# A DLRM tower: two batch tiles turned in square blocks on VectorE, repack copies dealt anew, third layer moved

### What does this kernel compute?

```python
e = jnp.stack([tbl_f[ids[:, f]] for f in 39 fields], axis=1)      # 512 x 39 x 64, f32
gram = jnp.einsum('bfd,bgd->bfg', e, e)
row, col = jnp.triu_indices(39, k=1)
z = gram[:, row, col]                                             # 512 x 741
h = jnp.concatenate([z, dense_ctx], axis=1)                       # 512 x 757
h = jnp.maximum(h @ W_top1 + b_top1, 0.0)                         # 757 -> 512
h = jnp.maximum(h @ W_top2 + b_top2, 0.0)                         # 512 -> 256
y = h @ W_top3                                                    # 256 -> 1
```

### What does the change do?

Tiles 2 and 3 are no longer turned on TensorE. VectorE turns them in blocks of 32 by 32, straight from the gathered rows to embT, eight instructions per group of fields. Six matmuls on zeros ("fill") stand on TensorE where the last turns of tile 2 stood. The first ids are loaded first on SyncE's queue, the next on ScalarE's, and for the first two fields the comparison comes before the subtractions. GpSimd no longer repacks half of tile 0: SyncE issues all twelve copies of it, and of tiles 1 and 2 nine, while ScalarE issues the other three between the activations of layer 1. The third layer's first part goes ahead of tile 3's layer 1.

```diff
+def issue(t, at):
+
+    return [("issue", t, at)]
...
 STEPS = (hots(0, 5) + turns(0, 0) + hots(6, 8) + turns(0, 1) + hots(9, 10) + turns(0, 2) + hots(11, 13) + turns(1, 0)
          + hots(14, 16) + turns(1, 1) + hots(17, 17) + turns(1, 2) + hots(18, 20) + turns(2, 0)
-         + [("gram", 0), ("gram", 1)] + turns(2, 1, 2) + [("gram", 2)] + layer1_of(0) + layer1_of(1) + turns(3, 0)
-         + [("l1", 2, 0), ("l1", 2, 1)] + turns(3, 1) + [("l1", 2, 2)] + turns(3, 2) + [("l1", 2, 3)]
-         + [("gram", 3), ("l2", 0), ("l1", 3, 0), ("l1", 3, 1), ("l3", 0), ("l1", 3, 2), ("l1", 3, 3), ("l2", 1), ("l3", 1)])
+         + [("gram", 0), ("gram", 1)] + turns(2, 1, 2) + fills(6) + [("gram", 2)]
+         + issue(1, 3) + [("l1", 0, 0)] + issue(1, 4) + [("l1", 0, 1)] + issue(1, 5) + [("l1", 0, 2), ("l1", 0, 3)]
+         + issue(2, 3) + [("l1", 1, 0)] + issue(2, 4) + [("l1", 1, 1)] + issue(2, 5) + [("l1", 1, 2), ("l1", 1, 3)]
+         + turns(3, 0) + layer1_of(2) + turns(3, 1, 2)
+         + [("gram", 3), ("l2", 0), ("l3", 0)] + layer1_of(3) + [("l2", 1), ("l3", 1)])
+TURNED_ON_PE = range(2)
 TURNS = [step[1:] for step in STEPS if step[0] == "turn"]
+PE_TURNS = [turn for turn in TURNS if turn[0] in TURNED_ON_PE]
 assert sorted(TURNS) == [(u, k) for u in range(TILES) for k in range(GROUPS)]
...
-    return t * GATHER_FIELDS + GROUP_AT[k] + (2 * (i % n) + i // n)
-
...
 
+            load_ids_lot(sp, 0)
             load_table(0)
-            load_ids_lot(sp, 1)
             load_table(1)
             load_ids_lot(sp, 2)
...
             for t in range(TILES - 1):
                 repack(sp, t, 0, BLOCKS, repacked[t])
-                if t not in repacked_by_pool:
-                    repack(sp, t, 1, BLOCKS, repacked[t])
+                repack(sp, t, 1, BLOCKS if t == 0 else BLOCKS[:SHARED_BLOCKS[0]], repacked[t])
             repack(sp, TILES - 1, 0, BLOCKS[:LATE_BLOCKS], repacked[TILES - 1])
...
                         ).then_inc(gathered[t][k], 16)
-                if t == 2:
-                    repack(pool, 0, 1, BLOCKS, repacked_by_pool[0])
-            repack(pool, TILES - 1, 1, BLOCKS, repacked_by_pool[TILES - 1])
+            repack(pool, TILES - 1, 1, BLOCKS, repacked_by_pool)
...
+            def second_part(s):
 
                 i, kc = s % RING, KC[s]
                 dve.wait_ge(table_in[i], 16 * len(TABLE_PIECES) * (s // RING + 1))
                 nc.vector.tensor_tensor(parts[:, i, 1, 0:kc, :], parts[:, i, 0, 0:kc, :], upper[:, i, 0, 0:kc, :, 1],
                                         ALU.subtract).then_inc(second_made, 1)
-                if s == 0:
-                    third_part(s)
-                    dve.wait_ge(first_row_made, 1)
-                    dve.wait_ge(ids_lot_in[0], 16)
-                    nc.vector.tensor_scalar(chunk_of[:, 0, 1, :], ids_all[0:TP, 0, 0, :],
-                                            first_row[:, KC_KINDS.index(kc), 1:2], None, ALU.add).then_inc(first_chunk_made, 1)
-                    dve.wait_ge(first_chunk_made, 1)
+
+            def first_chunk_half():
+
+                dve.wait_ge(first_row_made, 1)
+                dve.wait_ge(ids_lot_in[0], 16)
+                nc.vector.tensor_scalar(chunk_of[:, 0, 1, :], ids_all[0:TP, 0, 0, :],
+                                        first_row[:, KC_KINDS.index(KC[0]), 1:2], None, ALU.add).then_inc(first_chunk_made, 1)
+                dve.wait_ge(first_chunk_made, 1)
+
+            def compare(s):
+
+                kc = KC[s]
                 dve.wait_ge(chunk_of_made, 2 * s + 1)
                 if s >= AHEAD:
                     dve.wait_ge(hot_done, s - AHEAD + 1)
@@ -396,15 +402,39 @@
                     ins = nc.vector.tensor_scalar(hot[:, s % AHEAD, k:kc:kc // 2, :], chunk_of[:, s % AHEAD, :, :],
                                                   float(k), None, ALU.is_equal)
                 ins.then_inc(hot_made, 1)
-                if s > 0:
-                    third_part(s)
+
+            def prepare_hot(s):
+
+                if s == 0:
+                    first_chunk_half()
+                if s >= HOT_FIRST:
+                    second_part(s)
+                compare(s)
+                if s < HOT_FIRST:
+                    second_part(s)
+                third_part(s)
+
+            def turn_on_dve(t, k):
+
+                dve.wait_ge(gathered[t][k], 16 * GROUP_SIZES[k])
+                at, n = GROUP_AT[k], GROUP_SIZES[k]
+                first = DIM * emb_row(t, k, 0)
+                for q in range(TILE // SQUARE):
+                    h, b = divmod(SQUARE * q, HALF)
+                    rows = emb[SQUARE * q:SQUARE * (q + 1), first:first + DIM * n]\
+                        .rearrange("b (f e d) -> b f e d", e=DIM // SQUARE, d=SQUARE)
+                    for e in range(DIM // SQUARE):
+                        d = DIM * h + SQUARE * e
+                        ins = nc.vector.transpose(embT_bf[d:d + SQUARE, t, b:b + SQUARE, at:at + n].rearrange("d b f -> d f b"),
+                                                  rows[:, :, e, :])
+                ins.then_inc(turned_by_dve, 1)
 
             nc.vector.memset(h1[:, 0, :], 0.0).then_inc(warm_zeros, 1)
             for step in STEPS:
                 if step[0] == "hot":
                     prepare_hot(step[1])
-                elif step[0] == "turn" and odd_on_dve(*step[1:]):
-                    take_turned(nc.vector.tensor_copy, dve, step[1], step[2], 1, turn_out[1])
+                elif step[0] == "turn" and step[1] not in TURNED_ON_PE:
+                    turn_on_dve(*step[1:])
                 elif step[0] == "gram":
                     take_grams(nc.vector.tensor_copy, dve, step[1], 1)
...
             act.dma_start(idx[:, :], ids).then_inc(ids_in, 16)
-            load_ids_lot(act, 0)
+            load_ids_lot(act, 1)
             act.wait_ge(first_row_made, 1)
...
-                    t, k = step[1:]
-                    take_turned(copy, act, t, k, 0, turn_out[0])
-                    if not odd_on_dve(t, k):
-                        take_turned(copy, act, t, k, 1, turn_out[0])
+                    if step[1] in TURNED_ON_PE:
+                        for e in range(2):
+                            take_turned(copy, act, step[1], step[2], e, turn_out)
+                elif step[0] == "issue":
+                    repack(act, step[1], 1, BLOCKS[step[2]:step[2] + 1], repacked_by_act[step[1]])
                 elif step[0] == "gram":
                     take_grams(copy, act, step[1], 0)
                     if step[1] == TILES - 1:
-                        repack(act, TILES - 1, 0, BLOCKS[LATE_BLOCKS:], repacked[TILES - 1])
+                        repack(act, TILES - 1, 0, BLOCKS[LATE_BLOCKS:], repacked_by_act[TILES - 1])
                 elif step[0] == "l1":
...
                 pe.wait_ge(hot_made, s + 1)
+                if s < HOT_FIRST:
+                    pe.wait_ge(table_in[i], 16 * len(TABLE_PIECES))
...
                 pe.wait_ge(set_out, SETS)
-                pe.wait_ge(turn_out[0], act_turns(last_turn(t)))
-                if dve_turns(last_turn(t)):
-                    pe.wait_ge(turn_out[1], dve_turns(last_turn(t)))
+                pe.wait_ge(turn_out, 2 * len(PE_TURNS))
+                if t not in TURNED_ON_PE:
+                    pe.wait_ge(turned_by_dve, GROUPS * (t + 1) - len(PE_TURNS))
...
-                if m == 0:
-                    if t in repacked_by_pool:
-                        pe.wait_ge(repacked[t], 16 * REPACKS)
-                        pe.wait_ge(repacked_by_pool[t], 16 * REPACKS)
-                    else:
-                        pe.wait_ge(repacked[t], 16 * 2 * REPACKS)
+                if m == 0 and t == 0:
+                    pe.wait_ge(repacked[t], 16 * 2 * REPACKS)
+                elif m == 0 and t < TILES - 1:
+                    pe.wait_ge(repacked[t], 16 * (2 * REPACKS - len(SHARED_BLOCKS)))
+                    pe.wait_ge(repacked_by_act[t], 16 * len(SHARED_BLOCKS))
+                elif m == 0:
+                    pe.wait_ge(repacked[t], 16 * LATE_BLOCKS)
+                    pe.wait_ge(repacked_by_act[t], 16 * (REPACKS - LATE_BLOCKS))
+                    pe.wait_ge(repacked_by_pool, 16 * REPACKS)
...
-                    turn(*step[1:])
+                    if step[1] in TURNED_ON_PE:
+                        turn(*step[1:])
+                elif step[0] == "fill":
+                    nc.tensor.matmul(turn_ps[0][:, :], zero_words[:, 0:128], zero_words[:, 512:1024], start=True, stop=True)
                 elif step[0] == "gram":
```

More of the change, by code:

```diff
@@ L11 @@
 HALF = TILE // 2
+SQUARE = 32
 GW = 2 * FIELDS
@@ L74 @@
 LATE_BLOCKS = 4
+HOT_FIRST = 2
 def zt_rows():
@@ L101, in turns, with fills @@
     return [("turn", u, k) for k in groups]
+SHARED_BLOCKS = range(3, REPACKS)
+def fills(count):
+    return [("fill",)] * count
+def issue(t, at):
+    return [("issue", t, at)]
 STEPS = (hots(0, 5) + turns(0, 0) + hots(6, 8) + turns(0, 1) + hots(9, 10) + turns(0, 2) + hots(11, 13) + turns(1, 0)
```

(31 more changed lines are left out.)

### What does the profiler show before the change?

How to read it: one execution, slowest core, us unless ns; L and a number is a source line. 1 busy time by engine, 2 the same in 40 slices (tenths; PEclk the granted TensorE clock), 3 DMA queues, 4 the chain that set the end, 5 groups by cost and what they waited for, 6 DMA issues and landing times.

```text
span 133.6 us, 4524 instructions
## 1 busy us (share of the span) xinstructions
PE 126.9 (95%) x1944; PEld 115.1 (86%) x1944; DVE 80.5 (60%) x173; ACT 69.2 (52%) x131; POOL 83.6 (63%) x90
## 2 busy tenths in 40 slices
PE   5999999999999999999999999589999999997993
PEld 2379999898999989989998998579999999757691
DVE  1799999999999999999600778580000245500000
ACT  4269387667959548458123777471222456412222
POOL 1677777778778888887777789778778500270000
PEclk9999999999999999999999999999999999999999
DMA  3898787857868683759945115233332100050000
GB/s 122 278 335 242 230 237 213 262 102 263 246 181 276 174 263 66 199 125 334 332 60 167 29 34 139 71 79 76 88 74 56 28 1 5 0 134 5 0 0 1
DMA packets 11890, 18.46 MB, mean 138 GB/s; under 512 B 3986, under 2 KB 5560, under 8 KB 11870
## 3 DMA queue, kind: packets, MB, share of 16 engines
q1 hardware_dynamic: 8866, 15.00, 35.8%
q0 software_dynamic: 2688, 2.81, 10.7%
q10 hardware_dynamic: 316, 0.36, 0.9%
HBM read 16.37 MB, written 0.00 MB: 123 GB/s over the span
## 4 chain that ended last, share of the span: by engine, by line
PE 90%; ACT 2%; DMA 2%; SPq 2%; issue 1%; DVE 1%
PE gram_ps L503 46%; PE wide_ps L563 19%; PE gram_ps L542 10%; PE gram_ps L593 5%; PE wide_ps L542 4%; PE turn_ps L522 3%; DMA zT<-last_gram 2%; SPq L265 2%; ACT embT L414 2%; PE gram_ps L577 1%; PE turn_ps L585 1%; DVE last_gram L368 0%; ACT hot_words L414 0%; DVE h L402 0%; ACT h L448 0%
## 5 line engine op out<-in xcount | busy, mean ns | idle before, releaser
L342 POOL DMA_INDIRECT emb<-tbl,idx x72 | 76.9, 1068 | 24.9 <-issue 21.6
L503 PE MATMUL gram_ps<-hot_words,shared 125*64 125x256 bf16 x1116 | 62.3, 273 | 0.0
L503 PEld LDWEIGHTS gram_ps<-hot_words,shared 125*64 125x64 bf16 x1116 | 60.4, 110 | 1.3 <-issue 0.7
L396 DVE TENSOR_SCALAR hot_words<-chunk_of 125x1024 bf16<-125x1024 f16 x93 | 34.6, 433 | 0.1
L433 ACT ACTIVATE chunk_of<-shared,first_row 125x512 f16<-125x512 int32 x41 | 26.8, 712 | 7.9 <-DMA shared<-ids_hot 7.7
L563 PEld LDWEIGHTS wide_ps<-zT,w_sb 128*128 128x128 f32 x224 | 25.5, 192 | 2.7 <-issue 1.5
L563 PE MATMUL wide_ps<-zT,w_sb 128*128 128x128 f32 x224 | 26.2, 276 | 1.4 <-ACT hot_words L414 0.7
L358 DVE COPY embT<-turn_ps 64x256 f32<-64x256 f32 (+1 forms) x12 | 4.5, 379 | 24.5 <-PE turn_ps L522 24.3
L414 ACT ACTIVATE embT<-turn_ps 64x256 f32<-64x256 f32 (+1 forms) x36 | 13.5, 375 | 9.0 <-PE turn_ps L522 8.4
L383 DVE TENSOR_TENSOR shared<-shared 125x512 f32<-125x512 f32 (+1 forms) x21 | 15.5, 736 | 2.7 <-DMA shared<-tbl 2.6
L441 ACT ACTIVATE h<-wide_ps,b_sb 128x128 f32<-128x128 f32 x16 | 5.9, 367 | 19.4 <-PE wide_ps L563 19.4
(11 more groups left out here) (28 smaller groups left out, 48.9 us busy)
## 6 DMA issues: line engine op xcount, KB each, us to landing
shared<-ids_hot SPq DMA_DIRECT2D x9, 512.0 KB, 5.1
shared<-tbl SPq DMA_DIRECT2D x12, 224.0 KB
shared<-tbl SPq DMA_DIRECT2D x9, 280.0 KB
w_sb<-w SPq DMA_DIRECT2D x7, 256.0 KB
emb<-tbl,idx POOLq DMA_INDIRECT x72, 2.5
shared<-ids_hot SPq DMA_DIRECT2D x2, 256.0 KB
w_sb<-w SPq DMA_DIRECT2D x1, 512.0 KB
shared<-tbl SPq DMA_DIRECT2D x12, 26.0 KB
```

The costliest lines, as they stand in the source:

```text
L342: pool.indirect_dma_start(out=emb[:, DIM * row:DIM * (row + 1)], out_offset=None, in_=tables[ORDER[GROUP_AT[k] + i]], in_offset=bass.Indir ...
L396: ins = nc.vector.tensor_scalar(hot[:, s % AHEAD, k:kc:kc // 2, :], chunk_of[:, s % AHEAD, :, :], float(k), None, ALU.is_equal)
L503: ins = nc.tensor.matmul(gram_ps[g % 2][DIM * h:DIM * h + DIM, at:at + 256].rearrange("d (t b) -> d t b", t=TILES), upper[:, i, a, k, :, 1 ...
```

### How long did it take before?

| what | before |
|---|---|
| time, median of 3 runs | 136.68 us (136.14 to 137.05) |
| the profiled execution | 135.44 us, its span 133.6 us |
| busy share: PE, PEld, DVE, ACT, POOL | 95%, 86%, 60%, 52%, 63% |
| chain that ended last, by engine | PE 90%; ACT 2%; DMA 2%; SPq 2%; issue 1%; DVE 1% |
| warm-up products (16) | 1.46 to 8.02 us |
| lookups with the turns of tiles 0 and 1 and the first of tile 2 | 8.02 to 72.67 us |
| Gram products of tiles 0 and 1; of tile 2 | 73.39 to 82.58 us; 84.93 to 89.61 us |
| layer 1 of tiles 0 to 2, with the turns of tile 3 | 90.33 to 110.31 us |
| Gram product of tile 3 | 110.31 to 115.00 us |
| layer 1 of tile 3, with layer 3 of the rest in its middle | 120.99 to 129.05 us |
| granted TensorE clock | 1.00 in every stretch |

### What did the forecast say?

TensorE was taken as the bound, busy 95% of the span. The terms +2.1 - 1.0 - 0.7 - 0.1 gave +0.3 us; with a little for late repacks the forecast was 137.1 us, range 135.6 to 139.0.

### Faster or slower?

Run time went up by 5.6%.

The change made the kernel slower: 143.58 us (143.28 to 144.15, 4 runs) against 136.41 us for the kernel before (135.54 to 137.05, 4 runs), a ratio of 1.0558 with a 95% interval of 1.0504 to 1.0612. The forecast was 137.1 us, at most 139.0. The profiled execution after took 143.41 us with a span of 141.6 us; that of before took 135.44 us, at the low end of its runs, with a span of 133.6 us. So the two spans differ by 8.0 us where the medians differ by 7.2 us.

The account below looks back on a forecast made before the run.

Parts of the forecast that it names:

- 2.4 to 5.7 us, likeliest 3.7, for sixteen transposes: Before tile 2's Gram product: VectorE's sixteen block transposes take this long, so that product starts 2.1 us later.
- The six filling matmuls run inside that gap: Between second and third Gram products: the six fills fit in TensorE's wait for VectorE's transposes, with no term of their own.
- Removing tile 2's first turn gives nothing: During the last lookup: tile 2's first turn ran while ScalarE emptied that lookup, so removing it saves no time.
- At the start, at most 0.1 us: At the start: warm-up products, not the first comparison, release the lookups, so the new order gains at most 0.1 us.
- Tile 3's turns leave TensorE, 1.0 us: Tile 3's turns: three pieces of 0.44, 0.44 and 0.11 us leave TensorE, a gain of 1.0 us.
- The third layer moves into the wait, 0.7 us: At the wait for the last repack: the third layer's first part fills TensorE's idle time, a gain of 0.7 us.
- The repacks land before layer 1 needs them: SyncE's twelve repack issues at 0.77 us each end near 88.1 us, before layer 1 needs them near 92.5.
- The strongest way to a clearly slower time is transposes as slow as the copies, about 139 us.: Before tile 2's Gram product: transposes take 5.7 us instead of 3.7, giving about 139 us; chance of slower 0.26.

### Why was the prediction wrong?

**The main cause.** TensorE needs tile 2's turned rows as soon as it ends tile 1's Gram product. In the kernel before, TensorE turned the last two groups in 0.6 us and the copies out of PSUM took 1.47 us, a gap of 2.35 us. In the kernel after, VectorE turns them in sixteen 32x32-block transposes that can only start when its last eviction is done, and they take 7.59 us: the gap is 8.66 us, 6.3 us more. During it TensorE has 7.26 us without work, its granted clock falls from 1.00 to 0.50, and tile 2's Gram products take 7.53 us instead of 5.40, another 2.1 us. Together these are 8.4 us of gross loss, against a net 8.0 us between the two spans. It is shown from both sides: with these sixteen transposes alone put into the kernel before it took 143.36 us against 136.16 us, and with tile 2 back on TensorE in the kernel after (and the fills gone) it took 135.5 us, against 143.58 us.

**"2.4 to 5.7 us, likeliest 3.7, for sixteen transposes": wrong, this is the step that failed.** I took the price from a memset (512 elements in 0.48 us) and from copies (0.43 us for 256 elements), and called these two a bracket. They bracket plain streaming; nothing in them bears on the transposing or on writes as far apart as embT's layout wants. Measured, one transpose takes 0.64 us for 256 elements and 0.28 us for 64, the sum 7.59 us, beyond the upper end. Put side by side in one run, a packed copy of 256 elements took 245 ns, a packed transpose 438, a copy with writes 39 words apart 384, and a transpose with such writes 636. By these durations about 0.2 us each comes from the transposing and from the far-apart writes. The packed transpose costs (438 - 228) / 192 = 1.09 ns for each further element. The Trainium skill, Vector Engine (DVE) Microarchitecture Reference, section 3.8 The reshape front-end and per-opcode configuration, calls the transposing array "Pipelined to sustain one element per cycle per lane". The Trainium skill, VectorE: DVE Perf Modes, section Specifications, gives 0.96 GHz as the clock; from the two an estimate is 1.04 ns for each element. The packed slope agrees with it. In the kernel's layout the slope is (636 - 262) / 192 = 1.95 ns, so that estimate doesn't hold for writes far apart. The Trainium skill, SBUF — State Buffer, section Door 1: The DMA port swizzle, says that each access that crosses to a new 16-byte line pays a penalty. 39 words are 156 bytes, and the rows agree in kind: the copy took 139 ns more with such writes and the transpose 198.

**"The six filling matmuls run inside that gap": true and not enough.** They took 1.4 us of it. I treated a longer gap as costing its own length and nothing more; the clock was no term of the sum. With 36 fills instead of 6 the gap stayed at 8.48 us, the clock stayed at 1.00, the stage from tile 2's Gram products to layer 1 took 5.41 us instead of 7.53 and the kernel 140.96 us, 2.6 us less. In the kernel before, the 1.65 us that TensorE waited there had left the clock at 1.00. The Trainium skill, TensorE: Matmul & The Clock Gate, section Part 1: The HAM clock gate, says that an idle engine is put back to 1.2 GHz; the rows agree, with 0.50 granted near the end of the idle stretch. Plain copies in the place of the transposes cut them to 5.74 us, and the clock still fell: that kernel took 140.9 us.

**"Removing tile 2's first turn gives nothing": wrong by a sign.** I looked at what left TensorE and not at what came to VectorE. The turn had cost VectorE two copies, 0.87 us. Its eight transposes take 5.21 us, they can't start before the gather lands (71.08 us), and they end at 76.28, when tile 0's first evictions are already due. TensorE then waited 0.54 us for a free PSUM bank, and the Gram products of tiles 0 and 1 took 9.95 us instead of 9.19. With plain copies in the place of all transposes (3.50 us for these eight) they took 9.19 us again. Up to 71.08 us the chain of the kernel after runs through GpSimd's gathers, which hold 34.8% of it, and no longer through TensorE's lookups.

**"At the start, at most 0.1 us" of gain: wrong by a sign.** The lookups do begin a little earlier (7.49 instead of 7.95 us; 7.27 to 7.59 in all profiled runs with the new start, 7.70 to 7.95 with the old). But TensorE then waits once more for a comparison, 0.58 us just before 13.61 us, which it does in no run with the old start; the end of the lookups came 0.57 us later. The gather indices also landed later, so that GpSimd's first gather began at 5.66 us instead of 4.33. With the old start put back the kernel took 141.62 us, 2.0 us less. Of the 1.8 us between the profiled spans 0.7 lie at the lookups and 0.6 at tile 0's evictions; the gap was 0.2 us longer, and 0.7 came from a shorter half clock. That last part isn't shown to be the start's: a kernel with the new start and the same code up to there had the same shorter half clock (6.84 us for the stage, against 6.82 with the old start and 7.53 in the kernel after).

**"Tile 3's turns leave TensorE, 1.0 us": right for this kernel, with luck.** Layer 1 of tiles 0 to 2 took 18.99 us instead of 19.98. VectorE's 24 transposes there (12.86 us) end 6 us before TensorE needs them, but it is the long gap before that gave them this room. With tile 2 turned on TensorE again and the gap closed, the last sixteen waited for their gathered rows until 102.91 us, TensorE waited 0.71 us for them, and the same stretch took 19.97 us: nothing was won.

**"The third layer moves into the wait, 0.7 us": right.** From tile 3's Gram product to the end of the span it is 22.51 instead of 23.29 us.

**"The repacks land before layer 1 needs them": right.** TensorE never waited for one in the layer 1 of tiles 0 to 2; the later Gram product gave them more room than I had counted on. With the gap closed, a weight load of layer 1 did wait 0.19 us for one.

**"The strongest way to a clearly slower time is transposes as slow as the copies, about 139 us."** The direction was the right one to name, but the ceiling was put at the slowest operation that happened to be in the trace. The rest of the change, without tile 2's transposes, is worth between nothing and 0.9 us: 135.5 against 136.12 us, ratio 0.9971 (0.9932 to 1.001).

### What carries over to other kernels?

An operation that the profile doesn't contain can't be bracketed by the ones that it does: when such an operation stands on the critical path, take as its likeliest price the slowest relative plus something for what is new in it, and widen the range by it. Before a piece of work is moved from a loaded engine to an idle one, ask when its input arrives and what that engine must do next; the same block transposes cost 8 us for tile 2 and nothing for tile 3, and even there TensorE waited 0.71 us for them once the long gap ahead of them was gone. When an improvement is measured beside a new delay, look at whether it lasts without the delay. A gap that grows on TensorE costs its length and, once the granted clock falls, the slow work behind it as well; count both, or put enough fills into the whole of the gap.

### What did the runs show of the hardware?

- VectorE's 32-partition f32 transposes: 438 ns (256 elements) and 228 ns (64) packed, 636 and 262 ns with writes 39 words apart. Plain copies between the same tiles: 245 and 146 ns packed, 384 and 194 ns apart.
- The same transposes took 0.63 to 0.64 us with GpSimd issuing gathers beside them (84.8 to 92.1 us) and without (after 105.3 us), so GpSimd didn't slow them.
- One after another they start 0.65 us apart; where a copy followed a transpose, it began 0.49 us after the transpose's start. The two differ in more than the operation: in the kernel each transpose writes other partitions than the one before, while the added operations wrote the same 32 partitions four times in a row, and where they passed to other partitions (113.14, 114.21 and 115.06 us) the next began only when the last had ended. Whether transposes ordered so that neighbours write the same partitions would overlap wasn't tried.
- Sixteen plain copies in a row, at the same place in the kernel, took 5.74 us: most of them 0.39 to 0.40 us (256 elements) and 0.22 (64), with little or no overlap, but one 0.64, two 0.51 to 0.52 and three of the small ones 0.26 to 0.27 us. Such long ones came only while GpSimd issued gathers, which took 1.03 to 1.04 us there instead of 0.94; after 105 us, with its gathers over (the last ended at 104.78), no copy took over 0.41 us. So the two engines seem to hold each other up with copies, which they didn't with transposes; it wasn't tried by itself.
- The granted clock fell some 5 us into TensorE's idle stretch in the kernel after, but within 3.4 us in the run of copies (0.75 mean between 86 and 88 us, idle from 84.62): the same idleness doesn't meet the fall at the same moment. Nor does it come back at the same moment: the mean granted clock of the kernel after was 0.975 in one run and 0.964 in the three others. In three kernels the 48 Gram matmuls behind the idle stretch took 3.48 us, against 1.91 us at full clock.
